# Constants in a row on SyncE's queue, tables of VectorE ahead of the setup loop

**Trace summary.** How to read it: one execution, slowest core, us unless ns; L and a number is a source line. 1 busy time by engine, 2 the same in 40 slices (tenths; PEclk the granted TensorE clock), 3 DMA queues, 4 the chain that set the end, 5 groups by cost and what they waited for, 6 DMA issues and landing times. The chain is left out here.

```text
span 2337.2 us, 31683 instructions
## 1 busy us (share of the span) xinstructions
PE 1919.3 (82%) x9352; PEld 1320.9 (57%) x9352; DVE 2166.1 (93%) x2488; ACT 1331.3 (57%) x2548; POOL 1676.6 (72%) x1419
## 2 busy tenths in 40 slices
PE   5998887988798879887989798878989676867576
PEld 5776734665565556555655565656655443435454
DVE  4577639999999999999999999999999999999996
ACT  0111166657675757565755676566657575756452
POOL 1111139879887889788987988798878897888772
PEclk9999998999799979997999899998999798977676
DMA  8899615772467337733675357624772144211110
GB/s 323 349 414 403 252 37 149 209 193 78 133 194 205 100 104 193 194 107 102 181 200 148 90 153 216 173 78 145 212 200 76 44 105 122 59 35 43 36 36 10
DMA packets 229706, 356.61 MB, mean 153 GB/s; under 512 B 27024, under 2 KB 147472, under 8 KB 224944
## 3 DMA queue, kind: packets, MB, share of 16 engines
q1 hardware_dynamic: 212544, 334.06, 46.9%
q10 hardware_dynamic: 17008, 20.71, 2.7%
HBM read 331.33 MB, written 23.34 MB: 152 GB/s over the span
## 5 line engine op out<-in xcount | busy, mean ns | idle before, releaser
L517 POOL TENSOR_TENSOR big<-big,bcast 128x512 f32<-128x512 f32 x1024 | 1295.3, 1277 | 328.4 <-DVE big L1312 292.5
L1312 DVE TENSOR_TENSOR_SCAN big<-decay,state,big 128x512 f32<-128x512 f32 x922 | 1175.4, 1275 | 27.7 <-POOL big L517 27.5
L741 ACT ACTIVATE decay<-big,amat 128x512 f32<-128x512 f32 x1024 | 707.6, 691 | 708.2 <-DVE big L1312 628.1
L1071 PE MATMUL bank_t<-ident,big 128*128 128x128 f32 x3688 | 698.4, 307 | 265.3 <-DVE yT L1322 249.6
L1071 PEld LDWEIGHTS bank_t<-ident,big 128*128 128x128 f32 x3688 | 476.8, 155 | 599.9 <-DVE yT L1322 385.3
L1322 DVE SCALAR_TENSOR_TENSOR yT<-bank_t,ccol,yT 128x512 f32<-128x512 f32 x1024 | 744.6, 727 | 4.7 <-PE bank_t L1071 4.5
L978 PE MATMUL bank_g<-big,adj_all 128*128 128x256 f32 x1536 | 390.7, 386 | 0.3 <-DMA big<-xw_scratch 0.2
L978 PEld LDWEIGHTS bank_g<-big,adj_all 128*128 128x128 f32 x1536 | 280.2, 195 | 64.4 <-issue 37.8
L1005 PE MATMUL bank_a<-xlnT,win_c 128*128 128x512 f32 x512 | 277.9, 630 | 5.6 <-ACT big L665 4.9
L507 POOL TENSOR_TENSOR big<-big,th 128x512 f32<-128x512 f32 x128 | 163.2, 1276 | 31.0 <-ACT th L669 28.5
L473 POOL TENSOR_TENSOR ud<-ud,mhalf 128x1 f32<-128x1 f32 x32 | 17.6, 549 | 229.2 <-DVE ud L1236 229.2
(11 more groups left out here) (121 smaller groups left out, 1809.3 us busy)
## 6 DMA issues: line engine op xcount, KB each, us to landing
big<-in_adj SPq DMA_DIRECT2D x32, 2048.0 KB, 9.4
bcast<-b_scratch SPq DMA_DIRECT2D x256, 256.0 KB, 3.6
taps<-pre_scratch SPq DMA_DIRECT2D x224, 256.0 KB, 5.1
adj_all<-in_adjT SPq DMA_DIRECT2D x384, 128.0 KB, 3.4
big<-xw_scratch SPq DMA_DIRECT2D x384, 128.0 KB, 4.1
pre_scratch<-upre ACTq DMA_DIRECT2D x56, 256.0 KB, 5.6
adj_all<-in_adjT SPq DMA_DIRECT2D x32, 256.0 KB, 8.3
taps<-in_adjT SPq DMA_DIRECT2D x32, 256.0 KB, 9.3
```

Of the source, the lines that this page charges most:

```text
L517: nc.gpsimd.tensor_tensor(drive[:, unit % DRV_SLOTS, :], du[:, g * G + q, :], bcast[:, s % B_SLOTS, :], ALU.mult).then_inc(drive_ready, 1)
L741: nc.scalar.activation(decay[unit % DEC_SLOTS][:], delta[:, g * G + q, :], ACT.Exp, scale=amat[:, g * G + q, s:s + 1]).then_inc(decay_read ...
L1071: mm = nc.tensor.transpose(bank_t[b % T_BANKS][:, q * P:(q + 1) * P], hbuf[(k * UNITS + n - b + q) % H_SLOTS][:, b * P:(b + 1) * P], ident[:])
L1312: nc.vector.tensor_tensor_scan(hbuf[tile % H_SLOTS], decay[unit % DEC_SLOTS][:], drive[:, unit % DRV_SLOTS, :], state[:, s, g * G + q:g * ...
```

**Old kernel.**

| what | value |
|---|---|
| median of 3 runs | 2339.89 us (2333.09 to 2340.11) |
| profiled execution | 2339.03 us, span 2337.2 us |
| VectorE busy | 2166.1 us (93%) |
| TensorE busy | 1919.3 us (82%) |
| GpSimd busy | 1676.6 us (72%) |
| ScalarE busy | 1331.3 us (57%) |
| DMA share, 20 to 50 us / 100 to 150 us | 1.05 / 1.02 |
| DMA share, 0 to 20 us / 50 to 100 us | 0.90 / 0.71 |
| VectorE busy, 50 to 100 us / 100 to 150 us | 25.47 / 40.34 us |
| first scan starts | 344.94 us |

**Reference program.**

```python
def gnn(x, adj, W, b):
    a = adj + eye(4096)
    d = sum(a, axis=1) ** (-0.5)
    return relu((d[:, None] * a * d[None, :] @ x) @ W.T + b)

def mamba(x, ...):
    u, z = split(x @ W_in.T)
    u = silu(causal_conv4(u, conv_w) + conv_b)
    dt, B, C = split(u @ W_xproj.T, [32, 48])
    delta = softplus(dt @ W_dt.T + b_dt)
    A = -exp(A_log)
    # per step t: h = exp(delta_t * A) * h + delta_t * u_t * B_t;  y_t = h . C_t
    return ((y + u * D) * silu(z)) @ W_out.T

x = x + gnn(layernorm(x), adj, W, b)
x = x + (mamba(layernorm(x) @ W_fc1.T + b_fc1) @ W_fc2.T + b_fc2)
```

**Change tried.** The two lists of constants become one, wholly on SyncE's queue and ahead of the first row block; ScalarE issues none of them. TensorE waits for all constants before the bias product, where it waited for two of them before it and for the others behind it. VectorE makes `amat` and `taps_w` before the loop instead of behind it. The chunks are unchanged.

```diff
--- before.py
+++ after.py
@@ -279,7 +279,6 @@
         bank_g01 = [[bank_g, decay[DEC_SLOTS - 1]], bank_t]
 
 
-        first_landed = sem("first_landed")
         const_landed = sem("const_landed")
         late_landed = sem("late_landed")
         pool_const = sem("pool_const")
@@ -338,12 +337,10 @@
 
         block = ctx.enter_context(nc.Block())
 
-        FIRST = [
+        CONSTS = [
+            (winT, t["winT"].rearrange("(m p) e -> p m e", p=P)),
+            (wfc1, t["wfc1"].rearrange("(m p) f -> p m f", p=P)),
             (bfc1, t["bfc1"]),
-            (winT, t["winT"].rearrange("(m p) e -> p m e", p=P)),
-        ]
-        CONSTS = [
-            (wfc1, t["wfc1"].rearrange("(m p) f -> p m f", p=P)),
             (gnn_w, t["gnn_w"].rearrange("(f p) o -> p f o", p=P)),
             (convw[:], t["conv_w"]), (convw_c[:], t["conv_wc"]), (convb[:], t["conv_b"]), (bdt[:], t["b_dt"]), (dpar[:], t["D"]),
             (amat[:], t["A_log"]),
@@ -362,9 +359,11 @@
         @block.sync
         def _(sp):
             sp.sem_inc(out_stored, 32)
-            for dst, src in FIRST:
-                sp.dma_start(dst, src).then_inc(first_landed, 16)
-
+            for dst, src in CONSTS:
+                sp.dma_start(dst, src).then_inc(const_landed, 16)
+            sp.wait_ge(pool_const, 4)
+            for dst, src in PADDED:
+                sp.dma_start(dst, src).then_inc(const_landed, 16)
             with sp.Fori(0, NJ // SETUP_SLOTS) as jp:
                 for b in range(SETUP_SLOTS):
                     j = jp * SETUP_SLOTS + b
@@ -566,11 +565,6 @@
             for b in range(SETUP_SLOTS):
                 act.sem_inc(xw_stored[b], 16)
 
-            for dst, src in CONSTS:
-                act.dma_start(dst, src).then_inc(const_landed, 16)
-            act.wait_ge(pool_const, 4)
-            for dst, src in PADDED:
-                act.dma_start(dst, src).then_inc(const_landed, 16)
             act.wait_ge(const_landed, CONST_ALL)
             nc.scalar.activation(amat[:], amat[:], ACT.Exp).then_inc(act_const, 1)
             nc.scalar.activation(convb[:], convb[:], ACT.Copy, scale=0.5)
@@ -900,7 +894,8 @@
             pe.sem_inc(t_full, TB)
             pe.sem_inc(adj_free, ADJ_SLOTS)
             pe.sem_inc(adj0_free, SETUP_SLOTS)
-            pe.wait_ge(first_landed, 16 * len(FIRST))
+            pe.wait_ge(const_landed, CONST_ALL)
+            pe.wait_ge(pool_const, 6)
 
             dst = fill_a()
             for c in range(2 * CT):
@@ -908,9 +903,6 @@
                     mm = nc.tensor.matmul(dst[:, c:c + 1], winT[:, m, c * P:(c + 1) * P], bfc1[:, m:m + 1],
                                           start=(m == 0), stop=(m == KT - 1))
             mm.then_inc(a_full, 1)
-            pe.wait_ge(const_landed, CONST_ALL)
-            pe.wait_ge(pool_const, 6)
-
             def fold_out(i):
                 dst = fill_a()
                 for m in range(KT):
@@ -1219,6 +1211,19 @@
             dve.sem_inc(d_free, D_BANKS)
             dve.sem_inc(scanned, SCAN_FREE)
             dve.sem_inc(rows_free, 2)
+            dve.wait_ge(act_const, 1)
+            nc.vector.tensor_scalar(amat[:], amat[:], -1.0, None, ALU.mult).then_inc(dve_const, 1)
+            dve.wait_ge(const_landed, CONST_ALL)
+            dve.wait_ge(pool_const, 6)
+            nc.vector.tensor_tensor(fold, ident[:, 0:CG], ident[:, CG:2 * CG], ALU.add).then_inc(dve_const, 1)
+            for c in range(2, TAPS):
+                dve.wait_ge(dve_const, c)
+                nc.vector.tensor_tensor(fold, fold, ident[:, c * CG:(c + 1) * CG], ALU.add).then_inc(dve_const, 1)
+            dve.wait_ge(dve_const, TAPS)
+            for i in range(CT):
+                for c in range(TAPS):
+                    nc.vector.tensor_scalar(taps_w[:, i, c, :], fold, convw[:, i, c:c + 1], None, ALU.mult).then_inc(dve_const, 1)
+
             me.per = 2 * SETUP_SLOTS
             with dve.Fori(0, NJ // SETUP_SLOTS) as jp:
                 me.enter(jp)
@@ -1238,18 +1243,6 @@
                     nc.vector.tensor_scalar(xj[:, b, :], xj[:, b, :], mv[:, b, 0:1], srstd[:, b:b + 1],
                                             ALU.subtract, ALU.mult).then_inc(xn_ready, 1)
                 me.leave(NJ // SETUP_SLOTS)
-            dve.wait_ge(act_const, 1)
-            nc.vector.tensor_scalar(amat[:], amat[:], -1.0, None, ALU.mult).then_inc(dve_const, 1)
-            dve.wait_ge(const_landed, CONST_ALL)
-            dve.wait_ge(pool_const, 6)
-            nc.vector.tensor_tensor(fold, ident[:, 0:CG], ident[:, CG:2 * CG], ALU.add).then_inc(dve_const, 1)
-            for c in range(2, TAPS):
-                dve.wait_ge(dve_const, c)
-                nc.vector.tensor_tensor(fold, fold, ident[:, c * CG:(c + 1) * CG], ALU.add).then_inc(dve_const, 1)
-            dve.wait_ge(dve_const, TAPS)
-            for i in range(CT):
-                for c in range(TAPS):
-                    nc.vector.tensor_scalar(taps_w[:, i, c, :], fold, convw[:, i, c:c + 1], None, ALU.mult).then_inc(dve_const, 1)
             me.per = 3 * TB
 
             def x1_part(k, h, part, first=False):
```

**Effect.** The kernel needs nearly the same time, 0.24% less.

The changed kernel takes 2333.41 us (median of 20 runs, 2330.48 to 2338.28), the kernel before 2338.97 us (20 runs beside them, 2333.09 to 2343.39). The ratio is 0.9976, 95% interval 0.9969 to 0.9983: 5.6 us less, within 4.0 to 7.3 us. The profiled execution has a span of 2331.7 us, against 2337.2 us.

The account below looks back on a forecast made before the run. The prediction took TensorE's start of the setup loop as the bound: constants at 20 us, bias product over at 47.5 us, 5.0 us sooner, tables giving nothing, so 2339.9 - 5 = 2335 us, range 2328 to 2343 us.

Parts of the forecast that it names:

- The constants land at 20 us: Ahead of the setup loop: all constants, put behind winT on one queue, land at 20 us instead of 52.51 us.
- its two terms: For the constants' landing: winT at 15.5 us, then 5.5 us of queue work, partly done before, so 20 us.
- the 9.2% of engine time that the small queue used: Share of 60 us used by the constants' queue, taken as 5.5 us of all sixteen engines.
- The bias product then ends at 47.5 us and the loop starts 5.0 us earlier: On TensorE: 20 + 27.5 us gives 47.5 us, so loop work starts 5.0 us before the old 52.5 us.
- The loop follows TensorE's start rigidly: Setup loop: x buffers free only as TensorE finishes row blocks, so the fifth block's x moves from 66.2 to 61.2 us.
- The tables ahead of the loop cost nothing: VectorE before the loop: tables from 21 to 26.5 us, fifth reduction over at 58.7 us, ahead of x at 61.2 us.
- Taking the tables away behind the loop gives nothing: Behind the setup loop: no gain, as VectorE idles 9.12 us for TensorE there before 281.38 us.
- The chunks move as a whole: After the setup: only the 5 us count, shifting all chunks, so 2339.9 us becomes 2335 us.
- The way to slower: Small transfers on one queue land only at 30 us, bias product ends at 57.5 us, time 2345 us; slower given 0.08.

Follow-up runs that it names:

- constants alone: Against the changed kernel, amat and taps_w are made behind the setup loop again, so only the constants' move remains; 2333.76 us, ratio to the kernel before 0.9978.
- tables alone: Against the kernel before, only amat and taps_w are moved ahead of the setup loop, constants still on two queues; 2336.28 us, ratio 0.9992.
- bias product early: Against the changed kernel, b_fc1 and winT go first with their own semaphore and the bias product waits only for them; 2329.22 us, ratio to before 0.9962.
- rows held: Against the kernel before, tables ahead of the loop, row blocks issued and bias product started only after all constants landed, two queues kept; 2335.07 us, ratio 0.9981.

**Why the prediction was right.**

The main cause: the constants, landed at 19.5 instead of 52.5 us, stopped keeping TensorE from the setup loop, which it now enters at 46.88 us instead of 52.51 us. With the constants moved and the tables of VectorE left behind the loop, the kernel took 2333.76 us, against 2333.41 us with both moved and 2338.9 us with neither. With TensorE's bias product (the one-column matmuls ahead of the loop) also released as soon as b_fc1 and winT had landed, so that TensorE came to the loop at 41.61 us, the kernel took 2329.22 us.

- *The constants land at 20 us.* They landed at 19.55 us. The mechanism was right: what had made them late was the row blocks beside them. The last small transfer took 33.6 us before, and 6.0 us on the same ScalarE queue when the rows were held until the constants had landed. But its two terms missed by 2.0 and 1.5 us and cancelled, which is luck: winT landed at 13.5 us, not at 15.5 us (12.7 us from issue to landing, where it took 14.2 us), and the rest came 6.0 us behind it, not 4.5 us. The Trainium skill, "DMA: Bandwidth & Descriptors", section on queues, rings and completion order, says that each DMA engine takes turns between the queues it has work for, a packet at a time. The trace of the kernel before agrees: from 20 to 50 us ScalarE's queue passed 2381 packets and SyncE's 2257, with 0.89 and 10.83 MB. So the 9.2% of engine time that the small queue used does not show how long it needs beside a full one.
- *The bias product then ends at 47.5 us and the loop starts 5.0 us earlier.* It started 5.63 us earlier. The bias product, 27.47 us in both, was put 4.03 us later, and 9.52 us of waiting behind it went. This later start is the cost hidden in the change: when the product waited for its own two inputs alone, the kernel was 4.2 us faster still.
- *The loop follows TensorE's start rigidly.* Only nearly: 5.63 us at the start became 4.24 us at the fifth block's x, 4.77 us at the sixth row sum (76.46 to 71.69 us), 4.05 us at the last one and 3.85 us at the first scan. Of the first loss 1.3 us lie in the products that open the graph banks, which took 6.20 us instead of 4.92 us (last section). The fifth block's x was expected at 61.2 us; it was used at 61.99 us.
- *The tables ahead of the loop cost nothing.* VectorE finished them at 25.4 us (26.5 us was forecast, counted from 21 us and not from the 20 us of the sum), and the fifth row sum was over at 57.8 us (58.7 us was forecast), 4.15 us before its x. The slack was real but finite: with the tables ahead of the loop and the constants still on two queues, VectorE began its rows at 38.83 us, and its own pace of 6.95 us a row kept the kernel at 2336.28 us although TensorE was ready at 43 us.
- *Taking the tables away behind the loop gives nothing.* The idle time of VectorE there grew from 9.12 to 14.61 us.
- *The chunks move as a whole.* The time went down by 5.6 us, the forecast was 5 us. That these are so near is partly luck: the loop started 0.6 us better than forecast, 1.8 us of the gain were lost up to the first scan (3.85 us earlier in the one trace), and 1.7 us came back in the chunks. Where only parts of the change were made, or its waits were set otherwise, the gain at the first scan and the gain of the median differed by 0.9 us at most. The stretch of the chunks, with the same code, was 1990.6 to 1992.4 us in six traces, so the 1.7 us may be spread; this stays open.
- *The way to slower*, small transfers that land only at 30 us on one queue, did not come: the last one, `wdt`, took 5.8 us from issue to landing.

**What to carry to other kernels.**

A small transfer that a whole engine waits for belongs ahead of the bulk stream in the order of issue; a queue of its own does not protect it: here the last of twelve took 33.6 us beside the row blocks and 6.0 us with the row blocks held. When work is moved off a stretch, look first at what ended the idle time behind it: here some 5.5 us of tables of VectorE became 5.5 us more of waiting. And when one wait is made to cover more (all constants instead of two), ask what could have run on the smaller set: here that was a 27 us product, and it was worth another 4 us.

**What the runs showed of the hardware.**

The four products that open the graph banks (128x512, zero weights, eight records in the trace) ran at two speeds within one stretch, and for a different length of time in each kernel. The timeline of TensorE's weight loads in the kernel before, from 50 to 58 us:

```profile
53.52 0.34 PEld L959 LDWEIGHTS decay<-big,state 128*128 128x128 f32 x1 [0.52 <-issue]
54.37 0.34 PEld L959 LDWEIGHTS decay<-big,state 128*128 128x128 f32 x1 [0.52 <-issue]
55.23 0.25 PEld L959 LDWEIGHTS bank_t<-big,state 128*128 128x128 f32 x1 [0.52 <-issue]
55.71 0.19 PEld L959 LDWEIGHTS bank_t<-big,state 128*128 128x128 f32 x1 [0.24 <-issue]
56.14 0.19 PEld L959 LDWEIGHTS bank_t<-big,state 128*128 128x128 f32 x1 [0.24 <-issue]
```

The same in the changed kernel, from 46 to 54 us:

```profile
48.73 0.34 PEld L951 LDWEIGHTS decay<-big,state 128*128 128x128 f32 x1 [0.52 <-issue]
49.58 0.34 PEld L951 LDWEIGHTS bank_t<-big,state 128*128 128x128 f32 x1 [0.52 <-issue]
50.43 0.34 PEld L951 LDWEIGHTS bank_t<-big,state 128*128 128x128 f32 x1 [0.52 <-issue]
51.29 0.34 PEld L951 LDWEIGHTS bank_t<-big,state 128*128 128x128 f32 x1 [0.52 <-issue]
52.14 0.27 PEld L951 LDWEIGHTS bank_t<-big,state 128*128 128x128 f32 x1 [0.52 <-issue]
```

The loads follow each other at 0.85 us, and after the switch at 0.43 us, half of it: the two levels of the clock, 1.2 and 2.4 GHz, have this ratio. The granted clock of these stretches is printed as 1.00 in both kernels, so that column does not show this switch. Ahead of the products the engine had been idle for 9.5 us in the kernel before, and had run only one-column matmuls in the changed one. From the first of them to the first transpose of the loop it took 4.92 us before (52.51 to 57.43 us) and 6.20 us after (46.88 to 53.08 us): 1.3 us of the 5.6 us by which TensorE came earlier were lost here. In four further kernels, which differ in when the constants land and what the bias product and VectorE wait for, it was 5.68 us (constants alone), 6.44 us (tables alone), 5.27 us (bias product early) and 5.80 us (rows held), in one trace of each, so how much of this changes from one execution to the next is open. The Trainium skill, "TensorE: Matmul & The Clock Gate", Part 1, describes a clock gate that lets half the pulses through when the engine has lately not been busy; the ratio of the two spacings agrees with it, and so does the kernel before, where the products came behind 9.5 us of idleness. In the changed kernel the engine had not been idle: 27.47 us of one-column matmuls ran just ahead, TensorE counted as busy for 30.00 of the 30 us from 20 to 50 us, and the products still began at the lower speed. Why was not tested.
